# Spills of the normed output issued from ScalarE, and six buffers of x in the last part

## The edit

The spill of the normed output is issued by ScalarE instead of SyncE. The modelled work of issuing a DMA becomes 60 ns for every engine but GpSimd (before: for SyncE alone, and 600 ns for the others; no DMA was issued by ScalarE). The last part has six buffers of x instead of four, each with its own semaphores, and the small tile `brow3` is placed first in the region of the last part instead of last.

```diff
+NXF = 6
...
         def dma(eng, sm, after, emits, nbytes, first=0.0):
-            return Step({eng: (emits, 60.0 if eng == "sync" else 600.0)}, [t for t in after if t is not None],
+            return Step({eng: (emits, 600.0 if eng == "gpsimd" else 60.0)}, [t for t in after if t is not None],
                         None, 1, first, sm, nbytes / 330.0)
...
+            brow3 = B("brow3", 1024, BF16, 3)
             gb_rep = B("gb_rep", 1024, F32)
-            xf = [B("xf%d" % i, 1024, F32) for i in range(4)]
+            xf = [B("xf%d" % i, 1024, F32) for i in range(NXF)]
...
-            brow3 = B("brow3", 1024, BF16, 3)
...
                     last = [t]
-                    t = yield dma("sync", s_o, [t], [lambda e: e.dma_start(o_d[n, :, :], obn[:, 0:1024])], 2.5e5)
+                    t = yield dma("scalar", s_o, [t], [lambda e: e.dma_start(o_d[n, :, :], obn[:, 0:1024])], 2.5e5)
                     post("o_sp", n, t)
...
-                    i, j = n % NOF, n % 4
+                    i, j = n % NOF, n % NXF
...
-                    after = over if n < 4 else [(yield Need(("out", n - 4)))]
+                    after = over if n < NXF else [(yield Need(("out", n - NXF)))]
                     t = yield dma("sync", s_xf[j], after, [lambda e: e.dma_start(xf[j][:], x_r[n, :, :])], 5e5)
...
-                    t = yield dma("sync", s_out[n % 4], [t4], [lambda e, n=n: e.dma_start(out_r[n, :, :], x[:])], 5e5)
+                    t = yield dma("sync", s_out[n % NXF], [t4], [lambda e, n=n: e.dma_start(out_r[n, :, :], x[:])], 5e5)
```

More of the change, by code:

```diff
@@ L468, in build_nc @@
         s_of = [sem("s_of%d" % i) for i in range(NOF)]
-        s_xf = [sem("s_xf%d" % i) for i in range(4)]
-        s_out = [sem("s_out%d" % i) for i in range(4)]
+        s_xf = [sem("s_xf%d" % i) for i in range(NXF)]
+        s_out = [sem("s_out%d" % i) for i in range(NXF)]
         s_row = [sem("s_row%d" % i) for i in range(2)]
@@ L1459, in ln2a @@
                 for n in range(NC):
-                    x = xf[n % 4]
+                    x = xf[n % NXF]
                     bs = bst[n % 2]
@@ L1552, in weave @@
                       output(), ln2a(), ln2b(), ffn(), final(), residual()])
-            outs = [prog.board[("out", n)] for n in range(NC - 4, NC)]
+            outs = [prog.board[("out", n)] for n in range(NC - NXF, NC)]
             if target == "sync":
```

## What the kernel has to compute

```python
h = _layernorm(x) * (1 + ca) + sa
# attention: q, k, v by projections and causal convolutions; delta rule over chunks;
# local_mix from two FIR filters; gates; then per head:
o = w_global[..., None] * delta_out + (1.0 - w_global)[..., None] * local_mix
o = o * rsqrt(mean(o * o, -1, keepdims=True) + EPS) * rms_w
x = x + ga * (o.reshape(Bx, Lx, H * DV) @ Wo)
# feed-forward:
h = _layernorm(x) * (1 + cb) + sb
x = x + gb * tanh(h @ weight @ aux_weight1 @ aux_weight2 + bias)
```

## The kernel as it stood

| what | value |
|---|---|
| median of 3 runs | 896.2 us (893.57 to 897.06) |
| the profiled execution | 893.3 us |
| its span (slowest core) | 891.8 us |
| TensorE matmul busy | 739.8 us (83%) |
| VectorE busy | 594.9 us (67%) |
| ScalarE busy | 384.7 us (43%) |
| GpSimd busy | 180.5 us (20%) |

### Its profile

The page is one execution under the profiler, slowest core; times in us unless marked ns, Lnnn a source line. Parts: engine busy times, 40 slices in busy tenths (PEclk is TensorE's granted clock), DMA queues, the critical chain, the costliest instruction groups (busy, mean ns, idle before and its releaser), DMA issues.

```text
span 891.8 us, 17862 instructions; the slowest of 8 cores (875.8 to 891.8 us)
## 1 busy us (share of the span) xinstructions
PE 739.8 (83%) x6107; PEld 492.8 (55%) x6180; DVE 594.9 (67%) x1521; ACT 384.7 (43%) x810; POOL 180.5 (20%) x174
## 2 busy tenths in 40 slices
PE   0776699797887889889889999998898652999997
PEld 0333268565565667667667677677676330444442
DVE  0007033457888878878887887885877783778776
ACT  0221134344546556555446646565546332322222
POOL 1101000013313303411341341330331330000000
PEclk9996799869999999999999999999999885999999
DMA  8998971600111023151223122100053006265552
GB/s 140 149 147 138 150 148 49 171 3 2 25 61 25 14 36 84 25 108 26 36 37 85 25 37 37 25 14 37 1 102 113 2 12 149 65 184 154 170 166 95
DMA packets 53818, 67.92 MB, mean 76 GB/s; under 512 B 19324, under 2 KB 41891, under 8 KB 52578
## 3 DMA queue, kind: packets, MB, share of 16 engines
q0 software_dynamic: 26112, 27.31, 21.9%
q1 hardware_dynamic: 27618, 39.47, 14.1%
HBM read 75.18 MB, written 14.69 MB: 101 GB/s over the span
## 4 chain that ended last, share of the span: by engine, by line
PE 56%; DMA 14%; DVE 12%; issue 7%; ACT 6%; POOL 4%; DVEq 0%; SPq 0%; ACTq 0%; POOLq 0%
PE ps L786 12%; PE ps L830 7%; PE ps L1451 6%; PE ps L1511 6%; DMA w_sb<-w 4%; PE ps L691 3%; DMA wq_sb<-wmod 3%; DMA wk_sb<-wk 2%; POOL vbs L1131 2%; PE ps L1176 2%; DMA o_d<-ob 2%; DMA w1t_sb<-w1t 2%; PE ps L637 1%; DVE X L1245 1%; DVE E L970 1%
## 5 line engine op out<-in xcount | busy, mean ns | idle before, releaser
L1451 PE MATMUL ps<-wk_sb,ofm 128*128 128x512 bf16 x249 | 59.1, 386 | 21.8 <-DMA ofm<-o_d 21.4
L786 PE MATMUL ps<-h,wv_sb 128*128 128x256 bf16 x512 | 69.3, 275 | 0.1
L786 PE MATMUL ps<-h,wq_sb 128*128 128x256 bf16 x512 | 67.3, 275 | 0.3
L786 PE MATMUL ps<-h,wk_sb 128*128 128x256 bf16 x512 | 66.7, 272 | 1.1 <-ACT kst L843 0.4
L1125 POOL TENSOR_TENSOR eb<-vtm 128x1024 bf16<-128x1024 bf16 x16 | 35.2, 2198 | 158.1 <-ACT vtm L366 141.9
L1511 PE MATMUL ps<-wq_sb,h 128*128 128x512 bf16 x250 | 59.5, 380 | 0.5 <-issue 0.3
L1131 POOL TENSOR_SCALAR vbs<-vtm,gt 128x256 bf16<-128x256 bf16 x64 | 59.6, 943 | 0.0
L1530 ACT ACTIVATE th<-ps 128x512 f32<-128x512 f32 x32 | 19.1, 597 | 83.4 <-PE ps L1514 73.0
L786 PEld LDWEIGHTS ps<-h,wq_sb 128*128 128x128 bf16 x512 | 49.4, 99 | 8.8
L679 PE MATMUL ps<-w1t_sb,w_sb 128*128 128x512 bf16 x125 | 30.4, 402 | 27.8 <-DMA w1t_sb<-w1t 27.7
L786 PEld LDWEIGHTS ps<-h,wk_sb 128*128 128x128 bf16 x512 | 48.6, 98 | 8.8 <-issue 2.0
(11 more groups left out here) (226 smaller groups left out, 1821.2 us busy)
## 6 DMA issues: line engine op xcount, KB each, us to landing
xs<-x SPq DMA_DIRECT2D x16, 512.0 KB, 5.9
mst<-wmod POOLq DMA_DIRECT2D x16, 512.0 KB, 5.8
xf<-x SPq DMA_DIRECT2D x16, 512.0 KB, 4.0
out<-xf SPq DMA_DIRECT2D x16, 512.0 KB, 2.9
w_sb<-w POOLq DMA_DIRECT2D x4, 1024.0 KB, 15.9
o_d<-ob SPq DMA_DIRECT2D x16, 256.0 KB, 2.1
w1t_sb<-w1t POOLq DMA_DIRECT2D x2, 1024.0 KB, 17.7
wq_sb<-wmod POOLq DMA_DIRECT2D x1, 2048.0 KB, 22.3
```

What stands on the lines that cost most here:

```text
L786: (lambda e, g=g: e.matmul(bk[:, 256 * i:256 * (i + 1)], wt[:, 2048 * p + 256 * g + 128 * i:2048 * p + 256 * g + 128 * (i + 1)], hv[:, 256 ...
L1451: (lambda e, g=g: e.matmul(bk[:, :], ofm[n % NOF][:, 128 * g:128 * (g + 1)], wk_sb[:, 1024 * g + 512 * half:1024 * g + 512 * half + 512], ...
```

## Timing with the edit

Run time stayed within half a per cent, up by 0.36%.

The kernel after took 898.41 us (median of 9 runs, 896.17 to 899.75) beside 895.62 us for the kernel before (median of 9): a ratio of 1.0036, 95% interval 1.002 to 1.0051, so about 3.2 us slower. The profiled execution of after took 898.07 us, with a span of 896.5 us on core 0. One line is added near the top of the file, so L1452 of after is L1451 of before.

The account below looks back on a forecast made before the run. Waits in the engines' lists were to pace the recurrence, TensorE the last part; 0.9 + 0.5 us won less about 1 us lost was nearly nothing, and a possible reordering gain leaned it to 893.5 us, range 882 to 903.

Parts of the forecast that it names:

- The sum is nearly nothing: Spill waits and the copy at the hole: 0.9 + 0.5 us won, less about 1 us lost on ScalarE.
- The copy could go about 0.5 us sooner without the last spill ahead of it: SyncE's three-row copy at the hole: could go after 740.83 instead of 741.38, about 0.5 us sooner at most.
- The new order may place the casts before the last normalisation, so I lean to faster: Reordered lists may move bias-row casts ahead, taking up to half of the 21.4 us; faster 0.37, same 0.38, slower 0.25.
- 21.4 us hole: Between recurrence and last part: TensorE waits 21.4 us for the first transposed block.
- The way to slower that was named: ScalarE's list: spills wait for VectorE's normalisation, holding back casts and evacuations, about half a microsecond per 16 blocks, 904 us.

## Afterwards

### Why the prediction was wrong

The prediction was 893.5 us with a lean to faster, and a range of 882 to 903 us; the kernel took 898.4 us, inside the range but 0.36% slower than before (ratio 1.0036, interval 1.002 to 1.0051).

What happens between the middle part and the last part decides this case. A bias row is split into three bf16 rows by five steps, cast, subtract, cast, subtract, cast, with the casts on ScalarE and the subtractions on VectorE. SyncE then copies the three rows into `brow3` and, behind that copy, starts the transposed reads for the output product. "The passage" is the time from the last spill to the first output product.

- **Main cause.** The change let the list scheduler build another order of instructions from the first spill on. In VectorE's list that order moved the eight scalings of the output weights down to the end of the middle part, and the last subtraction of the bias-row split stands behind all eight. Before, the last scaling started at 730.01 and the subtraction at 738.69, ahead of the last spill at 740.9; now they started at 739.57 and 740.77, with the last spill at 739.74. The third cast, the copy into `brow3`, and the transposed reads of the first output blocks all stand behind it. Against the last spill the third cast began 3.2 us later than before (2.3 us behind it, not 0.9 us ahead), and the passage grew from 9.7 to 12.6 us. With the instruction order of the changed kernel but the spills issued by SyncE the ratio was 1.0037 (1.0023 to 1.0052), the same loss. With that one subtraction and its cast moved forward in the changed kernel, and nothing else, it took 888.5 us, a ratio of 0.9936 (0.9911 to 0.996). So it is shown that the new order makes the loss, and that this pair holds the passage in it. That the pair makes up all of the loss rests on the equal times, 3.2 and 2.9 us: with the same subtraction put later in the kernel before, the ratio was 1.0014 (0.9994 to 1.0033), which decides nothing.

- **"The sum is nearly nothing" (0.9 us and 0.5 us won, about 1 us lost on ScalarE).** That the moved issue and the six buffers are small was right. The issue price was equal (338 ns on ScalarE, 344 ns on SyncE), and in the new order moving it made no difference that shows (1.0036 against 1.0037). Six buffers of x alone gave 1.0007, interval 0.9991 to 1.0022, as a stretch in which TensorE is busy 39.69 of 40 us had said. The 0.9 us, a wait of the next write of the normed output for a spill, did go, but by the new order and not by a faster spill: the spills landed in 2.1 us as before, the wait was absent on all 8 cores in the new order from either engine, and with the old order and spills from ScalarE it was still there, up to 2.3 us.

- **"The copy could go about 0.5 us sooner without the last spill ahead of it" (failed).** It went later: 743.24, 3.5 us behind the last spill at 739.74, where before it went 0.5 us behind it (741.38 and 740.9). A freed SyncE wins nothing where the copy's own operand comes last. The prediction named this dependence and still booked the 0.5 us; it had read only the first of the three casts (735.20), not the third, which in the kernel before ended at 741.04, behind the normalisation's 740.83. Where the old order was kept and only the spills were issued by ScalarE, the copy did go with the last spill (741.29 and 741.3), but the first transposed read still began 4.0 us behind it (745.30), as in the kernel before (744.90 and 740.9).

- **"The new order may place the casts before the last normalisation, so I lean to faster" (the step that failed).** The place was right: the moved pair gained about 9 us on the changed kernel, and up to half of the 21.4 us hole was forecast to be had there. That size had no sum behind it, so that it came out near is luck. The direction was a guess. Two of the three casts did come forward, to 700.6 and 704.5, from 735.1 and 737.5; the third went back to 742.1. A chain is worth what its last link does.

- **Why that link went back.** This was read from the traces and the kernel's text and not tried by itself. In the old order GpSimd issued the load of the output weights at 655.48 and SyncE the broadcast of the row that scales them at 602.77; in the new one at 681.87 and 691.46, since the loads and products of the last modulation columns, which stand ahead of them, were put later (the last of these loads began at 571.43 in the old order and at 654.01 in the new). So the eight scalings of 1.28 us each came down to 726 to 741, where the subtraction was ready too: the cast ahead of it ended at 705.54. The generator of the scalings is listed ahead of that of the bias row, and the scheduler takes equal starts in that sequence. GpSimd's and SyncE's timelines of before, then of after:

```profile
655.48 0.66 POOL L1368 DMA_DIRECT2D wk_sb<-wo  x1 [2.02 <-PE ps L786]
```

```profile
602.77 0.34 SPq L1365 DMA_DIRECT2D mst<-row_d  x1
```

```profile
681.87 0.60 POOL L1369 DMA_DIRECT2D wk_sb<-wo  x1
```

```profile
691.46 0.34 SPq L1366 DMA_DIRECT2D mst<-row_d  x1
```

- **The way to slower that was named (spills holding ScalarE's list, 904 us) was not it.** In the new order issuing from ScalarE cost nothing that shows, and the loss is there without it. In the order of the kernel before it did cost: the same lists with the spills put into ScalarE's took 1.0027 of the time (1.0015 to 1.0038), about 2.4 us and not the 8 us that were named. Which waits make up those 2.4 us, and in which stage they lie, stays open.

### What to carry to other kernels

Where a scheduler lays out the lists, a change of one step's queue or modelled cost is a change of the whole order behind it: to judge it, run the new order with the old mechanism and the old order with the new mechanism, and read the ratio of each. At a passage between stages follow the last link of the chain that opens the next stage, here a 1.2 us subtraction and the cast behind it, and give that link its place by hand; moving these two entries of the lists won about 9 us, nearly three times the 3.2 us that the whole change lost. A priority that also pulls other work forward can give part of the gain back, so compare the pace of the stage before as well as the hole.

### What the runs showed that I had not expected

Issuing 16 spills from ScalarE cost about 2.4 us in an order laid out for SyncE (ratio 1.0027, interval 1.0015 to 1.0038), and nothing that shows in the order laid out with the spill in ScalarE's list (1.0036 from ScalarE against 1.0037 from SyncE). By these intervals the two findings are only just apart. And a high priority for two small subtractions, which brought the passage from the last spill to the first output product down to 2.5 us, came with a recurrence stage that was 4.8 us longer.
